# Masked attention scores as full-width matmuls, and fixed passes over constants at TensorE's waits

### What is the reference?

```python
x = x + L0_xattn(layernorm(x), ctx)
x = x + L0_ffn(x)                          # self-attention, then 8 experts, top 2
x = x + L1_xattn(layernorm(x), ctx, mask)  # mask: 8 x 56 x 1500
x = x + L1_ffn(x)                          # 8 experts, top 2
x = x + L2_xattn(layernorm(x), ctx, tri, pad)
x = x + L2_ffn(x)                          # gated attention
x = x + L3_xattn(layernorm(x), ctx)
x = x + L3_ffn(x)                          # 8 experts, top 2

# masked cross-attention of layer 1
scores = einsum('bhqd,bhkd->bhqk', Q, K) / sqrt(8)
scores = where(mask[:, None], -inf, scores)
out = einsum('bhqk,bhkd->bqhd', softmax(scores), V) @ W_O
```

### What does the change do?

The masked scores are no longer split by columns: each part of a quad is one matmul with all 128 weight columns, so a masked key tile has 8 score matmuls and not 32. The unmasked scores stay split. A new function `keep_busy` runs a fixed number of bf16 matmuls of 448 columns over two constants into a bank of PSUM that is idle at that place. It is called at fixed places between the attentions, ahead of a wait of TensorE: before and after each turn but the first, before the first scores of an attention, before the out-projection, after the first hidden matmuls of an expert stage, and at five places of the gated stage. Nothing reads its results.

```diff
@@ -707,6 +707,12 @@
         def _(pe):
             mm = nc.tensor.matmul
 
+            def keep_busy(n, bk):
+
+                for _ in range(n):
+                    mm(ps[0:T, bk, 0:448].rearrange("p (h k) -> p h k", k=T), id_b[0:T, 0:T],
+                       blk_b[0:T, :].unsqueeze(1).broadcast_to([T, 4, T]), start=True, stop=True)
+
             def by_columns(out_, weights_, moving, start=True, stop=True):
 
                 cols = weights_.shape[1]
@@ -729,20 +735,25 @@
                             after(pe, "dve", ph, f"b{p - 2}_{t}")
                         mm(ps[0:T, 4 * (p % 2) + t, 0:384], yT[:, t * T:(t + 1) * T], weights[:, p * 384:(p + 1) * 384],
                            start=True, stop=True).then_inc(pe_step, 1)
+                after(pe, "dve", ph, f"b{EP - 2}_{NT - 1}")
+                keep_busy(12, 3)
                 after(pe, "dve", ph, f"b{EP - 1}_{NT - 1}")
                 for t in range(NT):
                     nc.tensor.transpose(ps[0:HD2, 0, t * T:(t + 1) * T], qkv[:, t, 0:64], ident[0:T, 0:T])
                     last = nc.tensor.transpose(ps[0:HD2, 1, t * T:(t + 1) * T], qkv[:, t, 64:128], ident[0:T, 0:T])
                 last.then_inc(pe_step, 1)
+                keep_busy(4, 3)
                 after(pe, "act", ph, "qk_copied")
                 for t in range(NT):
                     cols = slice(t * T, (t + 1) * T)
                     last = mm(ps[0:T, 2, cols], big2[0:HD2, 0, cols], big2[0:HD2, 1, cols], start=True, stop=True)
                 last.then_inc(pe_step, 1)
+                keep_busy(12, 6)
                 after(pe, "act", ph, "s_exp")
                 for t in range(NT):
                     last = nc.tensor.transpose(ps[0:T, 3, t * T:(t + 1) * T], big2[0:T, 2, t * T:(t + 1) * T], ident[0:T, 0:T])
                 last.then_inc(pe_step, 1)
+                keep_busy(3, 6)
                 after(pe, "act", ph, "pt")
                 for t in range(NT):
                     last = mm(ps[0:T, 4, t * HD2:(t + 1) * HD2], big2[0:T, 3, t * T:(t + 1) * T], qkv[:, t, 128:192],
@@ -760,6 +771,7 @@
                             last = nc.tensor.transpose(ps[:, 2 * (t % 2) + half, c * T:(c + 1) * T], src, ident[0:T, 0:T])
                         last.then_inc(pe_step, 1)
 
+                keep_busy(8, 6)
                 turn_mixed(0)
                 for t in range(NT):
                     if t + 1 < NT:
@@ -846,8 +858,8 @@
                     if masked:
                         for part in range(2):
                             of = slice(part * SH, (part + 1) * SH)
-                            last = by_columns(dst.rearrange("p (h s) -> p h s", s=S)[:, :, of], kq[0:97 + SH, g % 2, part, quad, keys],
-                                              qb[0:97 + SH, g % 2, quad, :, of])
+                            last = mm(dst.rearrange("p (h s) -> p h s", s=S)[:, :, of], kq[0:97 + SH, g % 2, part, quad, keys],
+                                      qb[0:97 + SH, g % 2, quad, :, of], start=True, stop=True)
                     else:
                         last = by_columns(dst, kq[0:97, g % 2, 0, quad, keys], qb[0:97, g % 2, quad, :, :].rearrange("p h s -> p (h s)"))
                 last.then_inc(scores_done, 1)
@@ -874,6 +886,7 @@
                     if g % B == 0:
                         for item in head_items(g)[N_AUX:]:
                             side(item)
+                        keep_busy(7, BANK_PV)
                         scores(g, 0)
                     for kt, slot in enumerate(aux_slots(g)):
                         for item in slot[BEFORE]:
@@ -901,14 +914,20 @@
             by_columns(ps[:, BANK_PV, 0:2 * T], kvw[:, 0, 0:D], ctxT[:, 0, 0:2 * T])
             pe.wait_ge(cst_in, 16)
             src_of_turn = turn_sources()
+            seq = [p for p in program_order() if p[0] not in ("ln", "sim", "count")]
+            IDLE_BANK = {p[1]: {"out": 4, "self": 7, "moe": 2, "gated": 2}[seq[i - 1][0]] for i, p in enumerate(seq) if p[0] == "turn" and p[1]}
             for ph in program_order():
                 kind, n = ph
                 if kind == "turn":
                     src, before = src_of_turn[n]
+                    if n:
+                        keep_busy(12, IDLE_BANK[n])
                     for t in range(NT):
                         after(pe, "dve", before, f"norm{t}")
                         last = nc.tensor.transpose(ps[:, 0, t * T:(t + 1) * T], src[:, t, :], ident[0:T, 0:T])
                     last.then_inc(pe_step, 1)
+                    if n:
+                        keep_busy(3, 3)
                 elif kind == "sim":
                     after(pe, "dve", ph, "sim2")
                     mm(ps[:, 6, 0:E2], ones_f[:, :], sim2[:, 0, :], start=True, stop=True).then_inc(pe_step, 1)
@@ -974,6 +994,7 @@
                                 last.then_inc(pe_step, 1)
 
                     hidden(0)
+                    keep_busy(9, 6)
                     for e in range(E):
                         if e + 1 < E:
                             hidden(e + 1)
```

### Where does the old version spend its time?

The page is one execution under the profiler, slowest core; times in us unless marked ns, Lnnn a source line. Parts: engine busy times, 40 slices in busy tenths (PEclk is TensorE's granted clock), DMA queues, the critical chain, the costliest instruction groups (busy, mean ns, idle before and its releaser), DMA issues.

```text
span 1249.6 us, 55084 instructions
## 1 busy us (share of the span) xinstructions
PE 1039.1 (83%) x24976; PEld 763.3 (61%) x24976; DVE 722.7 (58%) x1851; ACT 632.7 (51%) x852; POOL 228.8 (18%) x189
## 2 busy tenths in 40 slices
PE   6799997788968777777698688887767789999698
PEld 2577766476736655555476366666554557778567
DVE  7788773532267656663313676666538487777222
ACT  3576766233236555555232466665530267777432
POOL 5521210400031111101001522332010032120000
PEclk9899999768989999999698899999988799999789
DMA  6433347100132565556322246556530103332011
GB/s 189 128 100 101 92 114 168 41 1 34 66 103 62 142 141 139 129 131 141 95 68 99 54 102 156 130 133 141 120 99 0 52 27 96 96 90 53 2 51 42
DMA packets 45781, 116.50 MB, mean 93 GB/s; under 512 B 11039, under 2 KB 15100, under 8 KB 45420
## 3 DMA queue, kind: packets, MB, share of 16 engines
q1 hardware_dynamic: 45548, 112.98, 35.4%
HBM read 46.56 MB, written 0.23 MB: 37 GB/s over the span
## 4 chain that ended last, share of the span: by engine, by line
PE 67%; issue 16%; DVE 9%; ACT 4%; POOL 3%; DMA 1%; POOLq 0%; SPq 0%; ACTq 0%; DVEq 0%
PE ps L715 36%; PE ps L866 10%; PE ps L972 7%; PE ps L956 7%; DVE mx_part L1373 2%; DVE masked_scores L1369 1%; DVE klo L1352 1%; PE ps L827 1%; PE ps L928 1%; ACT probs L1077 1%; DVE big L1303 1%; PE ps L1004 1%; ACT big L1129 1%; PE ps L910 1%; POOL rstd L607 1%
## 5 line engine op out<-in xcount | busy, mean ns | idle before, releaser
L1077 ACT ACTIVATE probs<-ps 125x896 f32<-125x896 f32 x384 | 349.7, 918 | 240.7 <-PE ps L715 238.2
L1369 DVE CUSTOM_DVE_ANT_0 masked_scores<-ps,mask_q 112x500 bf16<-112x500 f32 x384 | 244.0, 674 | 133.6 <-PE ps L715 129.7
L715 PE MATMUL ps<-khi,qn 128*32 128x500 f16 (+1 forms) x2880 | 294.5, 387 | 25.5 <-issue 7.0
L866 PE MATMUL ps<-probs,v_aug 125*18 125x112 f32 x6144 | 297.3, 262 | 19.9 <-issue 19.0
L715 PE MATMUL ps<-qb,kq 125*32 125x112 f16 (+1 forms) x9216 | 246.9, 232 | 41.7 <-issue 33.8
L715 PEld LDWEIGHTS ps<-qb,kq 125*32 125x32 f16 (+1 forms) x9216 | 205.9, 99 | 76.2 <-issue 53.9
L1373 DVE TENSOR_REDUCE mx_part<-ps 128x1 f32<-128x500 f32 x336 | 211.0, 671 | 70.4 <-PE ps L715 69.6
L866 PEld LDWEIGHTS ps<-probs,v_aug 125*18 125x18 f32 x6144 | 190.1, 99 | 99.7 <-issue 76.1
L715 PEld LDWEIGHTS ps<-khi,qn 128*32 128x32 f16 (+1 forms) x2880 | 93.9, 96 | 69.3 <-issue 23.4
L715 PE MATMUL ps<-kvw,ctxT 128*32 128x128 f32 (+1 forms) x3072 | 109.8, 277 | 11.8 <-issue 9.7
L715 PE MATMUL ps<-ctxT,kvw 128*32 128x500 f32 (+1 forms) x776 | 105.7, 602 | 12.0 <-DMA xb<-in_xb 9.0
(11 more groups left out here) (240 smaller groups left out, 1055.8 us busy)
## 6 DMA issues: line engine op xcount, KB each, us to landing
ctxT<-in_ctxT SPq DMA_DIRECT2D x32, 750.0 KB, 4.7
kq<-khi SPq DMA_DIRECT2D x128, 187.5 KB
weights<-in_moe SPq DMA_DIRECT2D x24, 512.0 KB, 3.3
kq<-khi SPq DMA_DIRECT2D x128, 93.8 KB
kq<-klo SPq DMA_DIRECT2D x64, 187.5 KB
kq<-mask_q SPq DMA_DIRECT2D x32, 328.1 KB
kq<-klo SPq DMA_DIRECT2D x64, 93.8 KB
xw<-in_xw SPq DMA_DIRECT2D x4, 448.0 KB, 4.3
```

Of the source, the lines that this page charges most:

```text
L715: last = mm(out_[m:m + n], weights_[:, m:m + n], moving, start=start, stop=stop)
L866: last = mm(ps[32 * j:32 * j + VW, BANK_PV, r * T:(r + 1) * T], v_aug[0:KK, g % 2, kt, t8, :], probs[0:KK, n % N_PROBS, t8 * T:(t8 + 1) * ...
L1077: A(probs[0:KK, n % N_PROBS, :].rearrange("p (a c) -> p a c", a=2), ps[0:KK, 2 * k:2 * k + 2, 0:448], ACT.Exp).then_inc(exp_done, 1)
L1369: V.tensor_tensor_reduce(out=masked_scores[:, i % 2, :], in0=ps[0:w, bk, 0:KP], in1=mask_q[:, g % 2, k * KP:(k + 1) * KP], scale=1.0, scal ...
```

### How fast was the old version?

| | |
|---|---|
| time, median of 3 runs | 1252.5 us (1251.87 to 1257.52) |
| the profiled execution | 1251.46 us, its span 1249.6 us |
| PE busy | 1039.1 us (83%), 24976 matmuls |
| DVE busy | 722.7 us (58%) |
| ACT busy | 632.7 us (51%) |
| mean granted TensorE clock | 0.933 |
| chain that ended last | PE 67%, issue 16%, DVE 9%, ACT 4%, POOL 3% |
| matmuls of keys by queries (`ps<-qb,kq`) | 9216: 6144 of 112 columns in the masked layers, 3072 of 224 in the others |
| a weight load of 32 columns of `kq` | 99 ns mean |
| a weight load of 128 x 128, f32, full width (line 956) | 209 ns mean |

### What happened to the run time?

Faster: a run takes 6.0% less time than it did.

The changed kernel takes 1172.67 us (median of 4 runs, 1170.78 to 1173.91) against 1252.18 us before: a ratio of 0.940, 95% interval 0.932 to 0.947. The profiled execution took 1170.78 us, its span is 1169.0 us, and the mean granted clock is 0.971 where it was 0.933.

The account below looks back on a forecast made before the run. Bounds of a masked attention: VectorE's 138 and 135 us busy and layer 3's 160 us with its full PE. Sum: 1252.5 - 80 (masked attentions) - 6 (passes, net) = 1167 us, between 1125 and 1210.

Parts of the forecast that it names:

- The masked layers wait for instructions: Masked attentions of layers 1 and 2: PE's instruction supply can't keep up; PE waits for nothing shown 44.5 of 200 us.
- Small matmuls are the reason: Masked layers 1 and 2: 6664 and 6265 matmuls against layer 3's 4589 over about the same columns; the change removes 4608.
- Some 75 us of waits should mostly go: Masked attentions of layers 1 and 2: PE's idle time by issue, some 75 us in both together, should mostly go.
- the 80 us that the forecast took off: Masked attentions of layers 1 and 2: their sum of 455 us falls by 80, to about 187 us each.
- A full-width weight load may not hide, 1350 us: Masked key tiles: load not hidden behind 112 columns, 1.67 us against 1.15 per tile, 100 us added; slower, chance 0.04.
- The bounds: Masked attentions: bounded by VectorE's 138 and 135 us busy and layer 3's 160 us with its full PE.
- The passes are worth 6 us net: Waits between the attentions, four layers: about 10 us back, less 4 us of passes that outlast their wait.
- the clock's, put at 10 us back: After the waits: full clock takes eight hidden matmuls from 4.94 to 3.01 us; about 10 us back over four layers.
- the 4 us put down: Passes between the attentions, over four layers: 4 us of passes that outlast their wait.

### Why was the prediction right?

The forecast was 1167 us, in a range of 1125 to 1210; the kernel takes 1172.7 us against 1252.2 before. The main cause: the split masked scores needed more TensorE instructions than the instruction queue delivered, and the full-width ones don't. With the full-width scores alone the kernel took 1187.3 us, ratio 0.946; with the passes alone 1239.9 us, ratio 0.988. That the total came within 6 us is in part luck: the masked attentions gave 69 us where the forecast took off 80, and the stages outside the attentions gave 15.5 where it had 6 for the passes.

- *The masked layers wait for instructions.* Right. The forecast read it from three facts of the profile before: all the attentions ran at about 28 matmuls per us whatever their shapes, no engine was busy all the time in the masked ones, and TensorE's idle time there had no releaser ("issue", 44.5 of 200 us). The last two hold. The first was a coincidence as far as the unmasked layer 3 goes: TensorE was busy there for 154 of 160 us, so its own work set the rate. After the change the waits by issue in layer 1's masked attention are 0.5 us. When the unmasked scores of the changed kernel were cut into twice as many matmuls over the same columns, each of the two unmasked attentions grew by 30 us and got such waits (25.4 us in layer 3, which then ran at 32 matmuls per us). In all the traces the stalls come at one place of a block of 256 instructions, the program of some 128 matmuls, which is one 16 KB packet of the DMA queue that carries TensorE's program. At 35 of the some 52 block ends in layer 1's masked attention before, TensorE stood still for 0.3 to 3.2 us. The Trainium skill, page "Runtime: NRT & Kernel Launch", section "Instruction fetch mechanics", says that the instruction memory is refilled in 16 KiB blocks of 256 instructions, and that the cost of crossing a block is mostly hidden. The blocks agree with this trace; the cost was not hidden here.
- *Small matmuls are the reason.* Right for the larger part, and not the whole. With the split scores kept and most copies of key and mask rows in the masked layers left out, the waits by issue fell from 75.0 to 47.2 us over the two layers with the same instructions. The forecast did not have this share of the copies; it did no harm, because with full-width scores the waits went away with all copies in place.
- *Some 75 us of waits should mostly go.* Right: 44.9 + 30.1 us in the two masked attentions went to 0.5 us. Of the 80 us that the forecast took off, 69 came. The missing part has a price that the forecast did not have: eight full-width matmuls take longer than the 32 split ones when no stall is in between. In the timeline of the kernel after:

```profile
452.02 0.57 PE L861 MATMUL ps<-qb,kq 125*128 125x112 f16 x8
452.52 0.40 PE L721 MATMUL ps<-oc,cst 128*32 128x112 f32 x8
```

  they hold TensorE for 452.52 - 452.02 = 0.50 us, 62 ns each; 0.50 us is also the median over the masked attentions. The split form of 32 held it for 0.39 us where it ran freely (1047.74 to 1048.13 us in the kernel with the unmasked scores in halves; 0.40 in the median of the kernel before's masked ones without a stall). Over 192 key tiles that is 0.11 x 192 = 21 us given back, an estimate; 75 - 21 = 54 us is within 7 us of the 61 us that the masked attentions lost with full width alone. What makes up these 7 us stays open.
- *A full-width weight load may not hide, 1350 us.* The full-width matmuls do take longer, but far less than this rival had it. The forecast priced it by the only full-width row there was, a 128 x 128 f32 load of 209 ns; the f16 matmul with its load takes 62 ns, and the load itself is listed with 98 ns (the number before the second bar), so a part of it lies under other work:

```profile
L861 PEld LDWEIGHTS ps<-qb,kq 125*128 125x128 f16 x1536 | 79.9, 98 | 56.3 <-issue 45.0
```

  That the load is what makes 62 ns of the matmul is not shown.
- *The bounds.* The forecast named VectorE's 138 us and layer 3's 160 as the bounds of a masked window and expected about 187 us each, since waits between VectorE and TensorE would stay. The windows ended at 197 and 189 us: the size was near, the reason was not. TensorE's listed waits for VectorE are some 7 us in layer 1's, and TensorE is busy for 188 and 181 us of the two: its own work bounds them now.
- *The passes are worth 6 us net.* The sign was right, and the size was rather too small. The passes alone gave a ratio of 0.988, and its interval is 7.5 to 22 us. With the full-width scores in place they gave 14.6 us by the medians (1187.3 to 1172.7), but 8 us by the ratios 0.946 and 0.940 to the kernel before, which was run anew beside the kernel without passes. In the profiles the stages outside the attentions became 13.5 us shorter. The term that was mis-sized is the clock's, put at 10 us back. The stretch after layer 3's out-projection went from a granted clock of 0.50 to 1.00, and eight hidden matmuls from 4.94 to 3.24 us. The gated stage took 65.0 us in each of the kernels without passes that were profiled, give or take 0.2, and 59.0 in each with them. Layer 3's expert stage (from its out-projection to the end) is less sure: 76.9, 76.9 and 73.3 us without passes, 70.2, 70.2 and 73.5 with them; the 73.5 is the passes-alone kernel, where the clock fell to 0.62 all the same. The passes also cost more than the 4 us put down: they hold 20 us of the chain of waits, part of it time that a wait would have held otherwise. In layer 1's expert stage nine of them outlast their wait by 1.70 us, and from its out-projection to the next layer's transpose that stage takes 71.9 us with passes and 71.2 without.

What stays open: what sets the 4.0 us that a block of instructions takes where the DMA engines are little used, and why the same passes kept the clock up in one kernel and not in the other. No run here settles either.

### What carries over to other kernels?

Where TensorE is idle by "issue", count the matmuls from one stall to the next: a constant distance, here 128 matmuls, points to the supply of instructions. The ceiling here was 27 to 32 matmuls per us, the lower end with much DMA traffic. An equal count of matmuls per us in stages of different shape is no sign by itself: layer 3 had it too, and was bound by its own work. Splitting a matmul by columns took less of TensorE's time (0.39 against 0.50 us for the same work here) as long as instructions came in; it pays only where the average count stays under that ceiling. Filling a wait with idle matmuls to keep the clock is worth what the matmuls behind the wait get back, and costs what the passes outlast the wait, so their number is set place by place.

### What was not expected of the hardware?

- Bulk DMA traffic slows TensorE's instruction supply: with the same instructions, blocks of 256 came 4.8 us apart in layer 1 at a DMA share of 0.53 and 4.3 us at 0.27, and the two masked attentions were 16.2 and 14.6 us shorter with most key copies left out. In layer 3, at 0.22, it was 4.0 us.
- Full-width f16 matmuls of 112 columns with a weight load each ran at 62 ns apiece; four column-split ones over the same columns took about 49 ns together (0.39 us for eight sets of four).
